# Attention groups at a fixed pitch beside a gated feed-forward: regrouped start, silu by its table, seven weight rooms

### Which function is being tuned?

```
xn   = layernorm(x)                                    # 2048 features, no affine
q,k,v = split(einsum('nlck,cki->nlci', xn32x64, Wqkv) + bqkv)   # 32 heads of 64 per token
attn = softmax(einsum('nldc,nled->nldce', q, k) / 8, axis=-1)   # per token and channel d: 32 x 32
ctx  = einsum('nldcm,nlcd->nldm', attn, v)             # transposed, then
s    = ctx @ Wout + bout
gate = silu(xn @ w_gate * s_gate);  up = xn @ w_up * s_up       # int8 weights, 2048 x 8192
g    = silu((gate * up) @ w_down * s_down)             # int8 weight, 8192 x 2048
out  = x + s * g
```

### Which lines change?

Slots are cut into 16 steps, and every engine's program is laid out by steps. Group t starts at step `base(t)`, 21.4 steps apart in gate/up and 22.6 in the down product; its exponential, sums, reciprocal, half addition and projection stand at fixed distances behind. The first 48 units are 12 weight blocks for each of the four token tiles in turn, so these 12 blocks are loaded four times. Only 512 tokens are normalized and transposed in front, with 48 q/k/v chunks (k not doubled in the product; the DMA doubles it), in four PSUM banks; the other tokens follow under the units through one bank. The first two sub-tiles' q/k/v go from their staging straight to `qkv`. Silu is one activation on a pair of units (four outputs in the down product). The down weights have seven rooms, three in the q/k/v weights' place. Gate/up results are stored by pairs. The ways `z_way` "A"/"M" and `paired` are in the code but not used.

```diff
-UNITS = ([(m, tt) for tt in range(NTT) for m in (0, 1)]
-         + [(m, tt) for m in range(2, M - 2) for tt in range(NTT)]
+NBH = 12
+UNITS = ([(m, tt) for tt in range(NTT) for m in range(NBH)]
+         + [(m, tt) for m in range(NBH, M - 2) for tt in range(NTT)]
          + [(m, tt) for tt in range(NTT) for m in (M - 2, M - 1)])
-RATE = 1.349
-def slot_of(t):
-    return U0 + int(t * RATE)
+STEPS = 16
+G0 = 60
+R1 = 21.4
+R2 = 22.6
+NG1 = int((NU * STEPS - G0) / R1)
+def base(t):
+    return G0 + int(min(t, NG1) * R1 + max(t - NG1, 0) * R2)
+D_EXP, D_SUM, D_RZ, D_ACC, D_PROJ = 10, 44, 46, 78, 100
+def z_way(t):
+    return "V"
+def ln_step(ti):
+    k = ti - 4
+    return STEPS * NBH * (k // 4) + (24 if k < 4 else 12) + 36 * (k % 4)
+def chunk_step(X):
+    return STEPS * Q_SLOT + 13 * (X - N_X)      # Q_SLOT = 36, N_X = 48
+NRING = 7
...
             def evict_unit(u):
-                e.wait_ge(p_ffn, u + 1)
-                o = e.activation(e_b, gate, AF.Relu, bias=lim_c[:, :], scale=sg_c[:, m:m + 1])
...
-                o = e.activation(gs[:, g * TT:(g + 1) * TT], gate, AF.Identity, scale=sg_c[:, m:m + 1])
...
-                e.activation(e_b, e_b, AF.Exp, bias=lim_c[:, :],
-                             scale=-1.0)._wait_ge(a_ffn, 6 * u + 1).then_inc(a_ffn, 1)
-                o = e.activation(us[:, b * TT:(b + 1) * TT], up, AF.Identity, scale=su_c[:, m:m + 1])
...
-                e.activation(e_b, e_b, AF.Ln, bias=ones_c[:, :])._wait_ge(a_ffn, 6 * u + 3).then_inc(a_ffn, 1)
-                e.activation(sig[:, b * TT:(b + 1) * TT], e_b, AF.Exp,
-                             scale=-1.0)._wait_ge(a_ffn, 6 * u + 5).then_inc(a_ffn, 1)
+                e.activation(gs[:, o:o + TT], pb[2 * (u % 2)][:, 0:TT], AF.Identity,
+                             scale=sg_c[:, m:m + 1])._wait_ge(p_ffn, u + 1).then_inc(a_cp, 1)
+                e.activation(us[:, o:o + TT], pb[2 * (u % 2) + 1][:, 0:TT], AF.Identity,
+                             scale=su_c[:, m:m + 1]).then_inc(a_cp, 1)
+            def silu(k):
+                pair = gs[:, (k % 2) * 1024:(k % 2 + 1) * 1024]
+                e.activation(pair, pair, AF.Silu)._wait_ge(a_cp, 4 * (k + 1)).then_inc(a_silu, 1)
...
+            def silu_down(gr):
+                e.activation(gs[:, :], gs[:, :], AF.Silu)._wait_ge(a_dn, 5 * gr + 4).then_inc(a_dn, 1)
...
-                e.tensor_tensor(g_v, g_v, sig[:, b * TT:(b + 1) * TT],
-                                ALU.mult)._wait_ge(a_ffn, 6 * (u + 1)).then_inc(v_fuse, 1)
-                e.tensor_tensor(g_v, g_v, us[:, b * TT:(b + 1) * TT],
-                                ALU.mult)._wait_ge(v_fuse, 2 * u + 1).then_inc(v_fuse, 1)
+            def fuse_math(k):
+                o = (k % 2) * 1024
+                e.tensor_tensor(gs[:, o:o + 1024], gs[:, o:o + 1024], us[:, o:o + 1024],
+                                ALU.mult)._wait_ge(a_silu, k + 1).then_inc(v_fuse, 1)
...
+            def scale_v(t):                     # stands between multiply(t + 3) and subtract(t + 3)
...
             def unit_start(u):
...
-                    e.wait_ge(a_ffn, 6 * (u - 1))
+                    e.wait_ge(a_cp, 2 * (u - 1))
...
+            for S in range(NSLOT * STEPS):      # TensorE's program
+                u, c = S // STEPS, S % STEPS
                 if u < NU:
-                    unit_start(u)
+                    if c == 0:
+                        unit_start(u)
+                    gate_up(u, c)
+                    if S < N_X // 2:
...
+                        qkv_chunk(2 * S)
+                        qkv_chunk(2 * S + 1)
+                else:
+                    b = 2 * (u - NU) + c // 8
+                    if c % 8 == 0:
+                        down_start(b)
+                    down(b, c % 8 * 2)
+                    down(b, c % 8 * 2 + 1)
+                for v in TR_T[S]:
+                    transpose7(v, k7)
+                for X in CH_T[S]:
+                    qkv_chunk7(X, k7)
+                for t in SUM_T[S]:
+                    sums(t)
+                for t in PROJ_T[S]:
+                    project(t)
...
+            def load_wgu(k):
+                e.wait_ge(p_ffn, WGU_END[k - 2] + 1)
+                e.dma_start(out=wring[:, (k % 2) * 4096:(k % 2 + 1) * 4096],
+                            in_=wgu_in[wgu_block(k)]).then_inc(d_w[k % 2], 16)
```

More of the change, by code:

```diff
@@ L82, with wgu_block, wgu_of @@
 NSLOT = NU + NB // 2
-RATE = 1.349
-def slot_of(t):
-    return U0 + int(t * RATE)
-GROUPS_AT = [[] for _ in range(NSLOT + 1)]
-for _t in range(NG + 5):
-    GROUPS_AT[slot_of(_t)].append(_t)
+STEPS = 16
+N_FIRST = NTT * NBH
+N_WGU = N_FIRST + (M - NBH)
+def wgu_block(k):
+    return k % NBH if k < N_FIRST else NBH + k - N_FIRST
+def wgu_of(u):
+    m, tt = UNITS[u]
+    return tt * NBH + m if m < NBH else N_FIRST + m - NBH
+WGU_END = [max(u for u in range(NU) if wgu_of(u) == k) for k in range(N_WGU)]
@@ new lines, with paired @@
+G0 = 60
[5 more added lines that the diff above has]
+D_EXP, D_SUM, D_RZ, D_ACC, D_PROJ = 10, 44, 46, 78, 100
+N_A = 25
+def z_way(t):
+    return "V"
+def paired(t):
+    return False
+ROOM = [t % 5 if t < N_A else (t - N_A + 5) % 6 for t in range(NG)]
+BEFORE = [max([v for v in range(t) if ROOM[v] == ROOM[t]], default=None) for t in range(NG)]
+IN_ROOM = [sum(ROOM[v] == ROOM[t] for v in range(t + 1)) for t in range(NG)]
@@ new lines, with n_z, n_zc @@
+PROJ_AT = [t for t in range(NG) if not paired(t) or t % 2 == 1]
+N_PROJ = [sum(v < t for v in PROJ_AT) for t in range(NG + 1)]
+N_ADDED = [sum(paired(v) and v % 2 == 1 for v in range(t)) for t in range(NG + 1)]
+N_BY_V = [sum(z_way(v) == "V" for v in range(t)) for t in range(NG + 1)]
+N_BY_A = [sum(z_way(v) == "A" for v in range(t)) for t in range(NG + 1)]
+NZ = 3
+def n_z(t):
+    return sum(z_way(v) != "V" and v % NZ == t % NZ for v in range(t + 1))
+def n_zc(t):
+    return sum(z_way(v) == "M" and v % NZ == t % NZ for v in range(t + 1))
@@ new lines, in ln_step, with table @@
+def ln_step(ti):
+    k = ti - 4
+    return STEPS * NBH * (k // 4) + (24 if k < 4 else 12) + 36 * (k % 4)
+Q_SLOT = 36
+N_X = 48
+def chunk_step(X):
+    return STEPS * Q_SLOT + 13 * (X - N_X)
+NRING = 7
+def table(last, step_of, items):
+    out = [[] for _ in range(last)]
+    for v in items:
+        out[min(step_of(v), last - 1)].append(v)
+    return out
+LAST = NSLOT * STEPS + 200
+EXP_T = table(LAST, lambda t: base(t) + D_EXP, range(NG))
+SUM_T = table(LAST, lambda t: base(t) + D_SUM, range(NG))
@@ new lines @@
+RZ_T = table(LAST, lambda t: base(t) + D_RZ, range(NG))
+ACC_T = table(LAST, lambda t: base(t) + D_ACC, range(NG))
+PROJ_T = table(LAST, lambda t: base(t) + D_PROJ, PROJ_AT)
+ZC_T = table(LAST, lambda t: base(t) + D_EXP + 8, range(NG))
+LN_T = table(LAST, lambda ti: ln_step(ti) + 14, range(4, 16))
+TR_T = table(LAST, lambda v: ln_step(v // 4) + 32 + 7 * (v % 4), range(16, 64))
+TRE_T = table(LAST, lambda v: ln_step(v // 4) + 34 + 7 * (v % 4), range(16, 64))
+CH_T = table(LAST, chunk_step, range(N_X, 4 * N_X))
@@ L95, in build_program @@
+CHE_T = table(LAST, lambda X: chunk_step(X) + 2, range(N_X, 4 * N_X))
 def build_program():
@@ L211, in build_program @@
         p_q = sem("p_q")
+        p_7 = sem("p_7")
         p_ffn = sem("p_ffn")
@@ new lines, in wait_tile, with st_before @@
+        def wait_tile(e, tt):
+            if tt == 0:
+                e.wait_ge(d_st[0], 16 * 6)
+                e.wait_ge(d_st[1], 16 * 6)
+                e.wait_ge(d_st[2], 16 * 6)
+                e.wait_ge(d_st[3], 16 * 6)
+            else:
+                e.wait_ge(d_st[0], 16 * (6 + 12 * tt))
+                e.wait_ge(d_st[1], 16 * (6 + 12 * tt))
+        def st_before(f):
+            n = 0
+            for v in range(f):
+                room = v % 4 if v < 12 else v % 2
+                if room == (f % 4 if f < 12 else f % 2):
+                    n += 4 if v % 12 < 4 else 1
+            return 16 * n
@@ L255, in load_fuse @@
                 if tt == 0:
[L256 to L261, removed]
+                    last = max(u for u, (m, t) in enumerate(UNITS) if t == 0 and m // 16 == q) // 2
+                    e.wait_ge(d_fst[0], 16 * (last // 2 + 1))
+                    e.wait_ge(d_fst[1], 16 * ((last + 1) // 2))
                     e.wait_ge(p_ffn, NU - 8 + 2 * (q + 1))
@@ L289, in store_y @@
             def store_y(n):
-                tt, j = n // J, j_of(n)
-                e.wait_ge(v_fin, 3 * (n + 1))
+                tt, j = n // J, n % J
+                e.wait_ge(v_fin, 2 * (n + 1))
                 e.dma_start(out=y_fm[j * 128:(j + 1) * 128, tt * TT:(tt + 1) * TT],
                             in_=xfin[n % 4]).then_inc(d_y[n % 4], 16)
[L295 to L311, removed]
+            for ti in range(4):
+                load_x(ti)
@@ new lines, in sync_engine @@
+            for f in range(12):
+                spill(f)
+            load_x(4)
+            load_x(5)
+            n_sub = 2
+            for S in range(NSLOT * STEPS + 64):
```

(178 more changed lines are left out.)

645 lines of the change are left out of this document (339 added, 306 removed).

### What does the profiler show before the change?

The page is one execution under the profiler, slowest core; times in us unless marked ns, Lnnn a source line. Parts: engine busy times, 40 slices in busy tenths (PEclk is TensorE's granted clock), DMA queues, the critical chain, the costliest instruction groups (busy, mean ns, idle before and its releaser), DMA issues.

```text
span 3512.6 us, 42368 instructions; the slowest of 8 cores (3437.2 to 3512.6 us)
## 1 busy us (share of the span) xinstructions
PE 3182.5 (91%) x14558; PEld 1351.6 (38%) x14848; DVE 2887.3 (82%) x3076; ACT 2435.8 (69%) x3009; POOL 407.9 (12%) x600
## 2 busy tenths in 40 slices
PE   4689999999999999999998999999999898899899
PEld 1233334443334443333443433333443343344344
DVE  4458889999888998999889999998899998899211
ACT  3467888888778888888788888776456455555223
POOL 0000000000000000000000000001221221122111
PEclk9978999999889999999889999987999999999999
DMA  5423444444444544545444444447789878887764
GB/s 175 127 92 92 125 108 131 116 127 122 112 108 105 130 114 115 131 110 134 105 120 114 122 102 110 102 107 208 208 236 304 234 226 256 259 227 233 241 211 164
DMA packets 236481, 541.37 MB, mean 154 GB/s; under 512 B 19056, under 2 KB 133744, under 8 KB 219760
## 3 DMA queue, kind: packets, MB, share of 16 engines
q0 software_dynamic: 85536, 353.95, 38.5%
q1 hardware_dynamic: 150016, 184.58, 16.8%
q10 hardware_dynamic: 720, 0.11, 0.0%
HBM read 213.00 MB, written 92.27 MB: 87 GB/s over the span
## 4 chain that ended last, share of the span: by engine, by line
PE 50%; DVE 23%; issue 12%; ACT 9%; DMA 5%; SPq 0%; DVEq 0%; ACTq 0%
PE pb L693 16%; PE pb L695 16%; PE pb L721 13%; DVE E_b L575 6%; DVE zl L589 4%; DVE E_b L578 4%; DMA y_fm<-fin 3%; DVE zl L593 2%; PE pb L744 2%; DMA fin<-s_d 2%; PE pb L732 1%; ACT e L377 1%; DVE bst L486 1%; DVE gs L516 1%; ACT e L391 1%
## 5 line engine op out<-in xcount | busy, mean ns | idle before, releaser
L695 PE MATMUL pb<-xn,wring 128*128 128x512 bf16 x4022 | 1611.1, 401 | 20.9 <-issue 5.0
L693 PE MATMUL pb<-xn,wring 128*128 128x512 bf16 x3973 | 1593.6, 401 | 4.2 <-issue 0.4
L426 ACT ACTIVATE E_b<-E_b 128x4096 bf16<-128x4096 bf16 x256 | 924.3, 3610 | 403.9 <-DVE E_b L578 403.5
L721 PE MATMUL pb<-xn,wring 128*128 128x512 bf16 x4003 | 932.7, 389 | 18.4 <-DMA wring<-wd_pk 7.2
L693 PEld LDWEIGHTS pb<-xn,wring 128*128 128x128 bf16 x4096 | 416.4, 102 | 585.0 <-issue 269.4
L695 PEld LDWEIGHTS pb<-xn,wring 128*128 128x128 bf16 x4096 | 417.2, 102 | 479.5 <-issue 161.6
L575 DVE TENSOR_TENSOR E_b<-qkv 128x4096 bf16<-128x4096 bf16 x256 | 584.9, 2285 | 20.3 <-PE pb L744 20.2
L721 PEld LDWEIGHTS pb<-xn,wring 128*128 128x128 bf16 x4096 | 399.7, 100 | 517.4 <-issue 102.5
L578 DVE TENSOR_TENSOR E_b<-E_b,smax 128x4096 bf16<-128x4096 bf16 x256 | 586.7, 2292 | 8.9
L609 DVE TENSOR_TENSOR E_b<-E_b,u_b 128x4096 bf16<-128x4096 bf16 x256 | 586.7, 2292 | 8.7
L811 POOL DMA_DIRECT2D E_b<-E_b x256 | 225.1, 879 | 1751.7 <-DVE E_b L609 1685.3
(11 more groups left out here) (60 smaller groups left out, 2047.7 us busy)
## 6 DMA issues: line engine op xcount, KB each, us to landing
E_b<-E_b POOLq DMA_DIRECT2D x256, 512.0 KB, 4.7
wring<-wd_pk POOLq DMA_DIRECT2D x256, 512.0 KB, 5.5
wring<-wgu_pk POOLq DMA_DIRECT2D x64, 1024.0 KB, 5.2
qkv_d<-fin SPq DMA_DIRECT2D x64, 512.0 KB, 4.3
fuse_d<-gs SPq DMA_DIRECT2D x256, 128.0 KB, 1.8
qkv<-qkv_d SPq DMA_DIRECT2D x32, 1024.0 KB, 7.0
xn<-fuse_d SPq DMA_DIRECT2D x16, 2048.0 KB, 11.9
E_b<-x_tm POOLq DMA_DIRECT2D x16, 1024.0 KB, 5.9
```

The costliest lines, as they stand in the source:

```text
L426: e.activation(ev, ev, AF.Exp)._wait_ge(v_msub, t + 1).then_inc(a_exp, 1)
L693: e.matmul(pb[2 * (u % 2)][:, 0:TT], wring[:, w + c * 128:w + (c + 1) * 128], rv, start=(c == 0), stop=(c == CH - 1))
L695: o = e.matmul(pb[2 * (u % 2) + 1][:, 0:TT], wring[:, w + (CH + c) * 128:w + (CH + c + 1) * 128], rv, start=(c == 0), stop=(c == CH - 1))
L721: o = e.matmul(pb[jj][:, 0:TT], wring[:, (b % 4) * 2048 + mi * 128:(b % 4) * 2048 + (mi + 1) * 128], xn[:, q * 8192 + mi * TT:q * 8192 + ( ...
```

### How fast was the old version?

| | before |
|---|---|
| timed runs | 3513.51 and 3811.91 us |
| profiled execution's own time | 3514.17 us |
| span of the profiled core (the slowest) | 3512.6 us |
| spans of the 8 cores | 3437.2 to 3512.6 us |
| granted TensorE clock, cores | 0.936 to 0.969 |
| PE / DVE / ACT / POOL busy | 3182.5 / 2887.3 / 2435.8 / 407.9 us |
| DMA | 541.37 MB, mean 154 GB/s |
| chain of waits, by engine | PE 50%, DVE 23%, issue 12%, ACT 9%, DMA 5% |

### What happened to the run time?

The kernel now needs 10.6% less time.

| | before | after |
|---|---|---|
| time, median | 3530.67 us (10 runs) | 3134.15 us (11 runs) |
| ratio | | 0.8936, 95% interval 0.8895 to 0.8977 |
| profiled core: span | 3512.6 us | 3125.5 us |
| granted clock, cores | 0.936 to 0.969 | 0.987 to 0.994 |
| PE / DVE / ACT busy | 3182.5 / 2887.3 / 2435.8 us | 2966.5 / 2697.9 / 2146.6 us |

A forecast was written before the change was run, and what follows sets the result against it. TensorE and VectorE were taken as nearly co-bound later on, neither at the start. 3513 - 55 (start) - 100 (gate/up) - 40 (down) = 3318 us; predicted 3315 us, between 3200 and 3440 us.

The forecast's parts named there:

- Gate/up: 11.8 us a group becomes 11.2, 100 us: Gate/up: one 1024-wide multiply per pair and ScalarE's shorter work bring 11.2 us a group against 11.8, saving 100 us.
- TensorE's own need: Gate/up: 21.4 steps of two matmuls, 9.4 us, plus about 1.1 us: 10.5 us a group, 11.1 at clock 0.95.
- The start gives 55 us: Start: 48 chunks instead of 64 and groups from step 60, less what 36 extra weight loads give back: 55 us.
- Down: 40 us: Down product: one multiply less on 64 outputs, 27 us, plus finer pacing and seven rooms: 40 us saved.
- That TensorE and VectorE are nearly co-bound in gate/up: Between 1000 and 1500 us TensorE is busy 468.98 and VectorE 458.05 of 500 us.
- ScalarE's part is off the path: Gate/up: ScalarE drops the exp/ln chain, frees banks after two copies, and its table switches stay off the path.
- VectorE's 0.67 us a group: Gate/up: VectorE time saved by one 1024-wide multiply per pair, at 1.34 units a group.
- The other side, 3540 us with a clock of 0.90 as TensorE gets denser: Weight loads and table switches delay units by about 1 us, clock falls: 3540 us; within 2% 0.09, slower 0.05.

### Why the prediction had the direction and missed the size

The kernel is 10.6% faster (ratio 0.8936, about 3507 to 3134 us) mainly because TensorE stopped pausing. Idle time of TensorE fell from 284 to 119 us in the median core, and its loss at 1.2 GHz from 81 to 24 us. Six of the eight cores in the profile of before also lost time at a granted clock of 0.81, which the change is not known to remove. Held against the two cores without it (6 and 7, span 3441 us), the kernel after (3112 us) has 188 us less idle time, 54 us less loss at half clock and 87 us less of the rest. What stopped the pauses, by single runs: silu by its table on pairs, put alone into the kernel before, took 3268 us where before took 3455; the placement of the attention groups in steps, undone alone in the kernel after (groups at whole slots, with the accumulating DMA kept at its distance), took 3236 us in one run where after took 3134 on another chip. The parts are not independent and do not have to add up.

- *Gate/up: 11.8 us a group becomes 11.2, 100 us*: this is the step that failed. The estimate worked out TensorE's own need as 10.5 us, then kept the clock of before, 0.95, and a little waiting, and so left 0.7 us a group, about 105 us in this stage, for losses. The need of 10.5 was right: the 208 units behind the first 48 take 1638 / 208 = 7.88 us each, times 21.4 / 16 is 10.5 us a group, at a granted clock of 1.00, and only some 30 us of idle time and half clock are left in the stage. It gave 170 us in the median core and 142 us against the two cores without 0.81 (1780 to 1638 us). The 0.95 was that of core 0, and between 1000 and 1500 us it came mostly from stretches at 0.81: cores 6 and 7 stood at 0.99 there. The 1.2 GHz that follows a pause does go with the pauses. With 16 pauses put into the kernel after, 7.7 us each in the mean, the clock fell from 0.99 to 0.97, the loss at 1.2 GHz rose by 31 us, and the kernel took 3261 us.
- *The start gives 55 us*, 115 lost there and part given back by 36 more weight loads: mis-sized by as much. The first 48 units are through at 484 us, 104 us earlier than on cores 6 and 7 of before (588); 30 of those come with silu on pairs alone. With the groups at whole slots the start takes 534 us, so about 50 are the placement in steps. TensorE waited 7.4 us for gate/up weights in all, so no price of the extra loads shows. The new order of work at the start was not isolated by a run; this is read from the stages of the traces.
- *Down: 40 us*: mis-sized; it gave 83 us (1073 to 990 us), of which silu on pairs alone gives 70. The estimate priced the one multiply less on VectorE, 27 us. The finer pacing and the seven weight rooms are in the remaining 13 us.
- *That TensorE and VectorE are nearly co-bound in gate/up* held: putting VectorE's saved 1 us per pair back into the kernel with silu on pairs cost 73 us.
- *ScalarE's part is off the path*, and the saving is VectorE's 0.67 us a group: right for the larger part, open for the rest. Up to the end of gate/up, silu on pairs gained 120 us. VectorE's work put back there took 78 of them away (of the stages; 73 of the time), and some 42 us are left for ScalarE's shorter chain, its earlier release of the banks or its saved time. VectorE's waits for the sigmoid do not measure that: they were 113 us on core 6 of before and 122 us in the kernel with silu on pairs alone, which is 187 us faster. The 339 us of table loads in the kernel after were not taken out by any run. ScalarE is 3% of its chain of waits, after 9% before, which speaks for a small price.
- *The other side, 3540 us with a clock of 0.90 as TensorE gets denser*, did not come: denser work ran at a higher clock. The profile of before has stretches at 0.81 on six of its eight cores, 399 us busy in the median core and about 75 us of loss. The Trainium skill, "TensorE: Matmul & The Clock Gate", section "Seeing it yourself", the note on the peak-current limiter, has a limiter to 13/16 of the clock once three cores of a die run dense matmuls. The level agrees with the 0.81, but all eight cores of the kernel after run denser, 2413 to 2461 records in 500 us against 2188 to 2287, and their profile shows none of it, so that here the measurement decides: the rule as it stands does not hold for every run of dense matmuls on all cores. What sets these stretches off stays open.

A theory made from the trace fell as well. The longest pauses of before in gate/up stood behind a block of 13 VectorE operations, once in eight groups; spreading the block out alone changed nothing (3450.63 against 3455.59 us). The long pauses gave way to shorter ones with the same sum: with VectorE 94% busy between 1000 and 2000 us, a delay taken away in one place came back as waits in others.

### What carries over to other kernels?

Where the engine that sets the time pauses often, work out its need at full clock and ask whether the change ends the pauses; here the need of 10.5 us a group was what came out, and neither the clock nor the waits of before were to be carried into the forecast. Read the granted clock on every core before using it: 0.95 on one core was 0.99 on another in the same profile. A sum of waits is not the price of what was waited for: VectorE's waits for ScalarE stayed at 113 to 122 us while the kernel became 187 us faster, and fell to 79 us in the one with the spread block, which was no faster. Putting the work back in a run gives the price, in those stages where it is put back. Between a DMA's issue and its use leave more than its time to land, in the units of the schedule: distances of 8 steps, 3.5 us, for one that takes 5.2 us cost about 108 us.

### What did the runs show of the hardware?

- Pauses of TensorE of 6 to 16 us, put into the kernel after 16 times, each came with 6.8 to 13.7 us at 1.2 GHz. In gate/up of the kernel before, pauses of 4.1 to 6.6 us came with 3.4 or 6.8 us of it.
- In the profile of before most stretches at 0.81 last about 160 us and begin 4 to 7 us after the clock has returned from 1.2 GHz; for instance on core 0 from 907 to 1067 us. Cores 0 and 1, 2 and 3, 4 and 5 have them nearly at the same times. None of the eight other profiles has one.
- At the start of the kernel before the granted clock column stands at 1.00 while matmuls go at half speed: 43 records in 16.77 us busy, 0.39 us each, against 0.219 later. The column's first record stands at 136 us, and the time between matmuls has to be looked at instead.

```profile
60.00:80.00 20.00, 16.77 (x43) 3.46 (x42) 7.01 (x11) 7.29 (x11) 0.53 (x1) 1.00 0.34 94
```
